# The stage ahead of gate and up: where the first weights are quantized, how keys and values are accumulated, and where the layer norm's mean is taken off

**Profiler page.** One profiled execution on the slowest core, in us unless ns is written; L12 is line 12 of the kernel. 1 busy time (PEld: TensorE's weight loads), 2 busy tenths in 40 slices (PEclk: granted clock), 3 DMA queues, 4 the chain that ended last, 5 costly groups with the idle time before them and its releaser, 6 DMA issues.

```text
span 1953.0 us, 22224 instructions; the slowest of 8 cores (1947.2 to 1953.0 us)
## 1 busy us (share of the span) xinstructions
PE 1549.2 (79%) x6824; PEld 693.0 (35%) x6824; DVE 1665.0 (85%) x1944; ACT 1103.3 (56%) x820; POOL 197.0 (10%) x164
## 2 busy tenths in 40 slices
PE   3879006999988999899989987999888878886760
PEld 2534002444433433344433333444333333332220
DVE  1363888999999999888999998789999989987758
ACT  3524224677666666667666666676666656644420
POOL 0000000000000000022000000220000002226670
PEclk8879558999999999999999999999999989997885
DMA  8701212443333333489533334995333339972104
GB/s 257 268 1 44 94 78 87 141 161 130 132 127 129 130 130 129 141 191 214 166 131 130 131 127 130 206 209 168 129 130 130 130 108 245 246 218 89 45 1 172
DMA packets 57573, 274.53 MB, mean 141 GB/s; under 512 B 6896, under 2 KB 7792, under 8 KB 32368
## 3 DMA queue, kind: packets, MB, share of 16 engines
q1 hardware_dynamic: 43632, 247.94, 37.9%
q0 software_dynamic: 13824, 25.17, 8.6%
HBM read 231.15 MB, written 41.94 MB: 140 GB/s over the span
## 4 chain that ended last, share of the span: by engine, by line
PE 35%; DVE 26%; issue 21%; ACT 9%; DMA 6%; SPq 1%; DVEq 1%; ACTq 0%; POOLq 0%; POOL 0%
PE bank L442 12%; PE bank L444 12%; PE bank L464 7%; ACT ABS L493 6%; DVE WQ L700 5%; DMA WST<-wdA 3%; DVE Y L692 3%; DVE ABS L644 2%; DVE Q L725 1%; DVE ABS L639 1%; DMA IQ<-xprev 1%; DVE INTER L750 1%; DVE Y L681 1%; PE bank L419 1%; PE bank L421 1%
## 5 line engine op out<-in xcount | busy, mean ns | idle before, releaser
L442 PE MATMUL bank<-XQ,WQ 128*128 128x512 bf16 x2048 | 788.2, 385 | 139.4 <-DVE WQ L700 91.5
L444 PE MATMUL bank<-XQ,WQ 128*128 128x512 bf16 x2048 | 788.2, 385 | 0.0
L496 ACT ACTIVATE WST<-WST 128x2048 bf16<-128x2048 uint16 x192 | 469.3, 2493 | 0.0
L681 DVE SCALAR_TENSOR_TENSOR Y<-WST,WINV 128x2048 f16<-128x2048 f32 x192 | 443.7, 2313 | 2.6 <-ACT WST L496 0.6
L493 ACT ACTIVATE ABS<-WST 128x2048 bf16<-128x2048 bf16 x192 | 363.2, 1901 | 25.0 <-DMA WST<-wdA 18.9
L464 PE MATMUL bank<-IQ,WQ 128*128 128x512 bf16 x1536 | 345.2, 386 | 40.2 <-DVE WQ L700 38.2
L442 PEld LDWEIGHTS bank<-XQ,WQ 128*128 128x128 bf16 x2048 | 202.6, 99 | 403.7 <-issue 175.2
L444 PEld LDWEIGHTS bank<-XQ,WQ 128*128 128x128 bf16 x2048 | 202.5, 99 | 242.0 <-issue 13.6
L504 ACT ACTIVATE INTER<-bank 128x512 f32<-128x512 f32 x128 | 76.4, 597 | 310.6 <-PE bank L444 300.3
L700 DVE TENSOR_TENSOR WQ<-Y,WEM 128x4096 bf16<-128x4096 f16 x96 | 220.8, 2300 | 22.8 <-DVE Y L692 21.1
L464 PEld LDWEIGHTS bank<-IQ,WQ 128*128 128x128 bf16 x1536 | 151.2, 99 | 230.2 <-issue 59.6
(11 more groups left out here) (116 smaller groups left out, 1103.6 us busy)
## 6 DMA issues: line engine op xcount, KB each, us to landing
WST<-wgA SPq DMA_DIRECT2D x64, 1024.0 KB, 5.8
WST<-wuA SPq DMA_DIRECT2D x64, 1024.0 KB, 4.9
WST<-wdA SPq DMA_DIRECT2D x64, 1024.0 KB, 6.8
resd<-YB POOLq DMA_DIRECT2D x54, 256.0 KB, 7.9
IQ<-xprev SPq DMA_DIRECT2D x16, 512.0 KB, 8.0
INTER<-xown SPq DMA_DIRECT2D x16, 512.0 KB, 16.0
resd<-INTER SPq DMA_DIRECT2D x16, 512.0 KB, 2.6
INTER<-resd SPq DMA_DIRECT2D x16, 512.0 KB, 12.0
```

The lines of the kernel that those rows point to most:

```text
L442: h.matmul(psG(n, hf)[:], wq[:, c * 128:(c + 1) * 128], xs, start=(c == 0), stop=(c == NC - 1))
L444: mm = h.matmul(psU(n, hf)[:], wq[:, 2048 + c * 128:2048 + (c + 1) * 128], xs, start=(c == 0), stop=(c == NC - 1))
L496: h.activation(lobf(wtile(v, i)), lo16(wtile(v, i)), Act.Copy, scale=STICKY).then_inc(w_stk, 1)
L681: h.scalar_tensor_tensor(Y16[:, i * 2048:(i + 1) * 2048].rearrange("p (c m) -> p c m", m=128), wtile(v, i).rearrange("p (c m) -> p c m", m ...
```

**Starting point.**

| what | value |
|---|---|
| median of 3 runs (lowest to highest) | 1957.96 us (1955.7 to 1967.89) |
| the profiled execution's own time, its span | 1954.54 us, 1953.0 us |
| spans of the 8 cores | 1947.2 to 1953.0 us |
| busy: TensorE (PE), VectorE (DVE), ScalarE (ACT) | 1549.2 us (79%), 1665.0 us (85%), 1103.3 us (56%) |
| chain that ended last: PE, DVE, issue, ACT, DMA | 35%, 26%, 21%, 9%, 6% |
| moved by DMA | 274.53 MB, mean 141 GB/s |

**Reference program.**

```python
# x: (4, 2048, 2048); D = 128; I = 8192
sigma = lambda a: elu(a) + 1
q, k, v = x @ w_q.T, x @ w_k.T, x @ w_v.T               # (b, s, 128)
memory = (sigma(q) @ M) / (sigma(q) @ z + eps)
num = einsum('bsd,bsde->bse', sigma(q), cumsum_s(sigma(k) outer v))
local = num / (einsum('bsd,bsd->bs', sigma(q), cumsum_s(sigma(k))) + eps)
x = layernorm(x + (g * memory + (1 - g) * local) @ w_o.T)
# mx: blocks of 32 share a power of two, elements rounded to a tiny float
lin = lambda a, w: mx_act(a) @ mx_weight(w).T
x = layernorm(x + lin(silu(lin(x, w_gate)) * lin(x, w_up), w_down))
```

**Change tried.**

- Units 0 and 1 are loaded in between the slots of `xprev`, and quantized while x loads; the attention's weights go into the still empty half of `INTER` instead. Unit 2 is quantized between the residual add and the normalization, up to its last step, which follows the quantization of x.
- The own rows' keys and values are accumulated slot by slot together with the queries (two chunks to a bank, cleared by a product with zeros) instead of chunk by chunk afterwards. ScalarE copies the values out.
- VectorE adds the 16 slots of x to `xsum` while they load. The output weights have their mean over the features taken off, and the mean of x is taken off in PSUM, by two more products into each bank of the residual add (`mhi` and `mlo`, the mean in two bf16 parts). The separate sum and subtraction of the mean fall away.
- x is quantized with the three steps of neighbouring slots interleaved, and three of the four halves of units 0 and 1 are multiplied slot by slot as `XQ` comes.

The diff, cut:

```diff
+                load_xp(2)
+                load_xp(3)
+                for i in range(2):
+                    load(0, i)
+                for c in range(4, 8):
+                    load_xp(c)
+                h.dma_start(out=wat[2], in_=wqA).then_inc(d_wat[2], 16)
+                h.dma_start(out=wat[3], in_=woA).then_inc(d_wat[3], 16)
+                for i in range(2):
+                    load(1, i)
+                for c in range(8, NC):
+                    load_xp(c)
                 for c in range(NC):
-                    h.dma_start(out=islot(c), in_=xown[c]).then_inc(d_xo[c], 16)
-                for v in range(2):
+                    h.wait_ge(xp_cast, c + 1)
+                    h.dma_start(out=islot(c), in_=xown[c]).then_inc(d_x[c], 16)
+                for v in range(2, 5):
                     for i in range(2):
                         load(v, i)
...
 # TensorE: projections of the own rows
                 for c in range(NC):
                     h.wait_ge(x_cast, c + 1)
...
-                for k in range(8):
-                    for c in range(NC):
-                        mm = h.matmul(bank[5 + k % 3][:, 0:256], XQ[:, c * T + k * 128:c * T + (k + 1) * 128],
-                                      wkv[:, c * 256:(c + 1) * 256], start=(c == 0), stop=(c == NC - 1))
-                    mm.then_inc(kv_mm, 1)
+                    for k in range(8):
+                        mm = h.matmul(kvbank(k), xbf(c)[:, k * 128:(k + 1) * 128], wkv[:, c * 256:(c + 1) * 256],
+                                      start=False, stop=(c == NC - 1 and k >= 4))
+                mm.then_inc(kv_mm, 1)
...
 # TensorE: residual add and sums
-                        h.matmul(ring[n % 4][:], wob[:, c * 128:(c + 1) * 128], obf[:, hf * HT:(hf + 1) * HT],
-                                 start=True, stop=True).then_inc(r_mm, 1)
+                        h.matmul(rbank[n % 4][:], wob[:, c * 128:(c + 1) * 128], obf[:, hf * HT:(hf + 1) * HT],
+                                 start=True, stop=False)
+                        h.matmul(rbank[n % 4][:], negb, mhi[hf], start=False, stop=False)
+                        h.matmul(rbank[n % 4][:], negb, mlo[hf], start=False, stop=True).then_inc(r_mm, 1)
...
-                        h.matmul(bank[1 + hf][:], onesh_s, ihalf(c, hf), start=(c == 0), stop=(c == NC - 1))
                         h.wait_ge(r_sq, n + 1)
-                        h.matmul(bank[3 + hf][:], onesh_s, lsq[n % 4], start=(c == 0),
+                        h.matmul(bank[1 + hf][:], onesh_s, lsq[n % 4], start=(c == 0),
                                  stop=(c == NC - 1)).then_inc(ln_sum, 1)
...
 # TensorE: the first two units
+                h.wait_ge(w_q, 2)
+                for c in range(NC):
+                    h.wait_ge(xq_o, c + 1)
+                    for n, hf in ((0, 0), (0, 1), (1, 0)):
+                        xs = XQ[:, c * T + hf * HT:c * T + (hf + 1) * HT]
+                        h.matmul(psG(n, hf)[:], WQ[n][:, c * 128:(c + 1) * 128], xs, start=(c == 0), stop=(c == NC - 1))
+                        mm = h.matmul(psU(n, hf)[:], WQ[n][:, 2048 + c * 128:2048 + (c + 1) * 128], xs,
+                                      start=(c == 0), stop=(c == NC - 1))
...
 # VectorE
+                tree(0)
+                quantize(0)
+                weight_mul(0)
...
+                tree(1)
+                quantize(1)
+                weight_mul(1)
                 (then the state from xprev, and:)
+                for c in range(1, NC):
+                    h.wait_ge(d_x[c], 32)
+                    for hf in range(2):
+                        acc_x = xsum[:, hf * HT:(hf + 1) * HT]
+                        h.tensor_tensor(acc_x, ihalf(0, hf) if c == 1 else acc_x, ihalf(c, hf), Alu.add).then_inc(x_add, 1)
...
+                tree(2)
+                quantize(2)
+                tree(3)
                 for hf in range(2):
...
-                            h.tensor_tensor(dst, dst, bank[1 + hf][:], Alu.subtract).then_inc(ln_cen, 1)
-                            h.wait_ge(ln_cen, n + 1)
                             h.tensor_tensor(dst, dst, rstd[hf], Alu.mult).then_inc(ln_nrm, 1)
...
-                for c in range(NC):
-                    inter_quant(c)
-                for v in range(1, NU + 2):
+                x_div(0)
+                for c in range(NC):
+                    if c > 0:
+                        x_mul(c - 1)
+                    x_clip(c)
+                    if c + 1 < NC:
+                        x_div(c + 1)
+                x_mul(NC - 1)
+                mul(0, 0)
+                weight_mul(2)
+                mul(0, 1)
+                mul(1, 0)
+                for v in range(3, NU + 2):
```

More of the change, by code:

```diff
@@ L134, in build_program @@
         YB = sb("YB", [128, 2 * HT])
[L135 to L138, removed]
+        IM = sb("IM", [128, 4 * T], BF16)
+        IABS, IRUN, IEM, IINV = (IM[:, i * T:(i + 1) * T] for i in range(4))
         Q8 = sb("Q8", [128, T], F8)
@@ L147, in build_program @@
         psP, psI = bank[6], bank[7]
+        kvbank = lambda k: bank[k % 4][:, (k // 4) * 256:(k // 4 + 1) * 256]
+        rbank = (bank[3], bank[4], bank[5], bank[7])
         islot = lambda t: INTER[:, t * T:(t + 1) * T]
@@ L174, in build_program @@
[L174 to L187, removed]
+        mwords = lambda a, n: IM[:, 2 * a:2 * (a + n)].bitcast(F32)
+        mhalfs = lambda a, n: IM[:, 2 * a:2 * a + n]
+        wat = [INTER[:, (8 + 2 * i) * T:(10 + 2 * i) * T] for i in range(4)]
+        xbf = lambda c: XQ[:, c * T:(c + 1) * T]
+        wkv, wqb, wob = IM, halfs(0, 2048), halfs(1024, 2048)
@@ new lines, in build_program @@
+        sqT, skT = words(2048, 1024), words(3072, 1024)
+        zeros = halfs(2048, 512)
+        skm = [words(4096 + 128 * k, 128) for k in range(8)]
+        v1m = [words(5120 + 130 * k, 129) for k in range(8)]
+        mzs = [words(6160 + 258 * i, 258) for i in range(2)]
+        psk = [words(6676 + 128 * i, 128) for i in range(2)]
+        pv1 = [words(6932 + 130 * i, 129) for i in range(2)]
+        xsum = words(6676, 1024)
+        wsum, wmean = words(7700, 1), words(7701, 1)
+        exq = [words(512 * i, 512) for i in range(2)]
@@ new lines, in build_program @@
+        obf = halfs(0, 1024)
+        msk = [mwords(128 * i, 128) for i in range(2)]
+        mout = mwords(256, 128)
+        obt = [mhalfs(384 + 64 * i, 128) for i in range(2)]
+        den, rec, rgs = mwords(512, 2), mwords(514, 2), mwords(516, 2)
+        mhi = [mhalfs(520 + 256 * i, 512) for i in range(2)]
+        mlo = [mhalfs(1032 + 256 * i, 512) for i in range(2)]
+        lsq = [words(a, 512) for a in (2048, 3072, 4096, 5120)]
+        rstd = [words(2560, 512), words(4608, 512)]
+        var = [words(3584, 512), words(5640, 512)]
@@ L191, in build_program @@
         identb = YB[:, 516:580].bitcast(BF16)
+        negb = YB[:, 580:644].bitcast(BF16)
+        pex = [YB[:, 644 + 128 * i:772 + 128 * i] for i in range(2)]
         acc = [words(512 * i, 512) for i in range(2)]
@@ L201, in build_program @@
         d_wat = [sem(f"d_wat{i}") for i in range(4)]
-        d_xp = [sem(f"d_xp{i}") for i in range(4)]
-        d_xo = [sem(f"d_xo{c}") for c in range(NC)]
+        d_x = [sem(f"d_x{c}") for c in range(NC)]
         d_w = [[sem(f"d_w{s}{i}") for i in range(2)] for s in range(2)]
@@ L301, in _ @@
                     h.dma_start(out=resd[c], in_=islot(c)).then_inc(d_spill, 16)
-                for v in range(3, NU):
+                for v in range(5, NU):
                     for i in range(2):
                         load(v, i)
-                    if v >= 4 and UNITS[v - 4][0] == "dn" and UNITS[v - 4][1] == NG - 2:
+                    if UNITS[v - 4][0] == "dn" and UNITS[v - 4][1] == NG - 2:
                         for j in (2 * UNITS[v - 4][2], 2 * UNITS[v - 4][2] + 1):
                             e = (NG - 2) * NC * 2 + 2 * j
-                            h.wait_ge(iq_y, NC + (NG - 1) * NC + j + 1)
+                            h.wait_ge(iq_y, (NG - 1) * NC + j + 1)
                             for k in (e, e + 1):
@@ L328, in perm_weights, with perm_x, perm_inter, clear_kv @@
                              start=True, stop=True).then_inc(w_perm, 1)
[L330 to L337, removed]
+                def perm_x(hf):
+                    h.wait_ge(x_run, (hf + 1) * (NC - 1))
+                    if hf > 0:
+                        h.wait_ge(x_max, hf)
+                    h.matmul(psI[:], swapb[:], IRUN[:, hf * HT:(hf + 1) * HT], start=True, stop=True).then_inc(x_perm, 1)
+                def perm_inter(g, hf):
+                    h.wait_ge(i_run, (g + 1) * (NC - 1))
+                    if hf > 0 or g > 0:
+                        h.wait_ge(i_max, 2 * g + hf)
                     h.matmul(psI[:], swapb[:], IRUN[:, hf * HT:(hf + 1) * HT], start=True, stop=True).then_inc(i_perm, 1)
+                def clear_kv():
+                    for k in range(4):
```

(216 more changed lines are left out.)

312 lines of the change are left out of this document (148 added, 164 removed).

**Predicted.** Up to 309 us the kernel was taken as a line of stages, each bound by one engine, with both engines busy behind it. 25 us added and 67 removed gave 42 won, from 1958 to 1916 us, range 1893 to 1943.

**After the run.** The kernel now needs 2.3% less time.

The changed kernel took 1917.07 us (median of 4 runs, 1912.88 to 1918.34) against 1957.18 us, a ratio of 0.9770 (95% interval 0.9744 to 0.9796). Measured again later, it gave 0.9755 (0.9715 to 0.9795).

The account below looks back on a forecast made before the run.

Parts of the forecast that it names:

- The sums: TensorE's two sums after the residual add: removing one of two equal sums takes away half of the 53 us, 26.
- The subtraction: In VectorE's normalization: removing 21.8 us of subtraction wins some 20 after the smaller maxima that replace the large ones.
- TensorE's products under the quantization: Ahead of the loop: 96 products of units 0 and 1 run under TensorE's 47.2 us wait for quantized slots, saving 21 us.
- VectorE's two units, left behind in the load: Two units' quantization moves into a load stretch where VectorE was busy 5.44 of 52 us, saving about 21 us.
- 16 us of load: At the front: two units' weights, 4.2 MB ahead of x, cost 16 us at 262 GB/s.
- both engines enter the loop further ahead: At the loop's start: VectorE and TensorE are both over nine tenths busy, so front gains last only if both lead.
- 18 us added up to the scan's end: Load, projection and scan: early weights, TensorE's pace per slot and four chunks' sigmas in the scan add 18 us in all.
- 7 us for the residual add's three products: Residual add: three products a bank instead of one; at granted clock 0.59 TensorE would pace it, some 7 us more.
- the way to 1979 us: TensorE's clock stays at 0.50 to 0.59 through projection, residual add and sums, ending near 1979 us; slower by over 1%: 0.04.
- The loop itself is unchanged.: The loop after the front: no term for it in the sum of 25 us added and 67 removed.

**Why the prediction was right, and which steps of it were not.**

Forecast was 1916 us, measured 1917.07; the direction and the main mechanism held, but the sum came out with errors that cancel: up to the scan's end it added 11.5 us too little, at the sums it removed 12.8 too little. All times of stages here are means of the 8 cores.

**The main cause.** The kernel in front of the loop is a line of stages, and the mean taken off in PSUM shortens two of them. With the mean put back alone the ratio rose from 0.977 to 0.992, two thirds of what was won (0.015 of 0.023), and 32.2 of the 48.3 us by which the changed kernel enters the loop earlier were gone.

**The sums, forecast as half of 53 us, 26 won.** They gave 38.8 us: from the last residual add to the first variance 55.0 us before, 16.2 after. This term was under-sized, because it counted TensorE's products and not what else stood ahead of the variance. One sum of half a slot takes TensorE 0.86 us, so before the change the sums of x and of its square advance by 1.72 us a half slot, and ScalarE's squares keep that pace, since each waits for sums four half slots back. Timeline of the kernel before (start, length in us, engine, line, operation; in brackets the idle time and who ended it): the variance (L859) waits for ScalarE's square of the mean (L590). In that engine's program this stands behind all 32 squares (L582), the second half's too, and behind the steps of the second weight unit (L493, L496), which come ahead of the last three squares.

```profile
182.05 0.63 ACT L582 ACTIVATE IQ<-INTER 128x512 f32<-128x512 f32 x1 [1.09 <-PE bank L421]
...
182.59 3.69 ACT L493 ACTIVATE ABS<-WST 128x2048 bf16<-128x2048 bf16 x2
...
186.19 4.80 ACT L496 ACTIVATE WST<-WST 128x2048 bf16<-128x2048 uint16 x2
...
190.85 1.65 ACT L582 ACTIVATE IQ<-INTER 128x512 f32<-128x512 f32 x3
...
192.40 0.58 ACT L590 ACTIVATE IQ<-bank 128x512 f32<-128x512 f32 x1
193.08 0.69 DVE L859 SCALAR_TENSOR_TENSOR IQ<-bank,IQ 128x512 f32<-128x512 f32 x1 [3.75 <-ACT IQ L590]
```

The change does three things here. It removes the sums of x, and with them the square of the mean, so that the variance waits for no step of ScalarE and only the first half's 16 sums, 13.8 us, come ahead of it. It lets 10 of the 32 squares follow the first half's root on ScalarE, and it puts the weight steps between earlier squares or behind the root. TensorE's timeline of the changed kernel shows the 16 sums: two records are one sum, so the first half ends with the sixth record of the last row, near 184.6 us.

```profile
169.82 4.45 PE L471 MATMUL bank<-IQ,YB 128*128 128x512 f32 x10
...
174.22 7.04 PE L471 MATMUL bank<-IQ,YB 128*128 128x512 f32 x16
...
181.80 7.10 PE L471 MATMUL bank<-IQ,YB 128*128 128x512 f32 x16 [0.55 <-ACT IQ L623]
```

The prediction saw the halved products and not ScalarE's order. With the mean put back, and the new order kept, the stretch was 33.6 us: the second sum and the mean's square were worth 17.4 of the 38.8 us, and the order of ScalarE's program the other 21.4. No run divides these 21.4; by estimate, ten squares at 1.72 us are 17.2 of them, and the weight steps some 4.7, since the last three squares at that pace would have let the mean's square start near 187.7 us and not at 192.4. With one sum the order is worth less: with all squares put back ahead of the root, the normalization began 27.8 us after the last residual add (cores 0 to 3), in the changed kernel measured beside it 21.7, root included.

Chain of waits of the changed kernel (start, length in us, what): VectorE, which quantizes unit 2 between the residual add and the variance (L968), is done within a microsecond of those sums, so neither alone holds the stage now.

```profile
177.71 2.29 DVE Y L797
180.10 1.24 DVE Y L803
...
182.57 1.23 DVE ABS L755
183.90 0.70 DVE ABS L760
184.69 0.44 DVE ABS L765
185.57 0.69 DVE IQ L968
186.35 3.36 DVE IQ L970
```

The Trainium skill, PSUM — Partial Sum Buffer, section Engine vs sequencer instructions, says that the queues of ScalarE, VectorE and GpSimd are strictly first in, first out. The timeline of the kernel before agrees: the square of the mean started at 192.40 us, behind the other half's squares.

**The subtraction, forecast as some 20 us.** Right: the normalization lost 21.6 us, and putting the mean back cost it 24.2, for a subtraction busy 21.8.

**TensorE's products under the quantization, forecast as 21 us.** Right: with all slots awaited first, unit 3 comes 18.7 us later, and TensorE's wait for the slots is 42.6 us again, for 18.3.

**VectorE's two units, left behind in the load, forecast as about as much.** The size came near: with the weights loaded and quantized late, the stretch from the first division of x to unit 3 took 83.2 us, with them early 66.4, so 16.8 are saved. But their price is as large: the early weights delay the own rows' casts by 17 us, and with the weights late the kernel took 1910.34 us, ratio 0.976, the same. The forecast counted 16 us of load among the costs, and did not see that the two cancel. Before the change the same stretch took 88.5 us, and 86.0 with all slots awaited first: undoing either part alone loses most of the 22.1 us, as the forecast had it when it asked that both engines enter the loop further ahead.

**18 us added up to the scan's end.** Under-sized: it was 29.5 us (115.3 to 144.8). With the early weights undone the scan ended 17.6 us earlier, near the 16 that the forecast gave them. With keys and values after the queries it ended 9.0 us earlier, and the kernel took 1900.98 us beside 1911.99 for the changed kernel on the same chip; the prediction took streaming for a small cost of TensorE's pace. With the mean put back it ended 3.2 us earlier: the mean's own preparation, which the sum left out. Streaming put both sets of products on the engine that already paced the projection, and put their sigmas behind all of it: TensorE idled 7.32 us ahead of the scan's first product. The Trainium skill, Perfetto Trace Analysis, section Optimization Strategy, says that where the busiest engine changes over time, interleaving the regimes may help. The trace agrees for VectorE's quantization with TensorE's products, worth 18.7 us; two sets of products on TensorE are no such pair.

**7 us for the residual add's three products, at a low clock.** The add's end moved 4.7 us more than the scan's, and 4.6 of that went with the mean put back. The granted clock in that stretch was 0.89, between the levels of 1.2 and 2.4 GHz, and not 0.59: the first products came 0.43 us apart, and from 151.7 us on 0.22. TensorE had been busy 19.04 of the 36 us before it at 0.75, and the clock stood at 1.00 in the sums behind it. So the way to 1979 us, a clock that stays low, did not come.

**"The loop itself is unchanged."** Its program is, its time was not: the lead of 49.3 us at unit 16, 7 more than the forecast 42, was 39.5 at the last unit. That the total came within about 1 us of the forecast is therefore luck. A second profile of the same kernel kept 47.1 of 50.2, so no part of the change is shown to cause the loss; what lengthens the stretches of down products in one execution and not in another was not settled.

**What to carry to other kernels.**

Price a stage by what stands ahead of its release in each engine's own program, not by its busiest engine alone: here the order of ScalarE's program held 21.4 us of the sums' stage and the removed products, with the mean's square, 17.4. Work moved into a load is paid for where its bytes delay the bytes behind them; here 17 us of delay bought 17 us. Interleaving paid here between two engines of which one idled (18.7 us), and cost 11 us where both sets of products ran on one engine and two others waited for the first set.

**What the runs showed of the hardware.**

One kernel, the changed one, gave two profiles whose loops differ by 6.7 us (the lead fell by 9.8 in one, 3.1 in the other), 5.7 of it in the stretches where down products, 2 MB of weights per unit and the accumulating stores run together. A difference of a few us between versions of this kernel's front is therefore better read from a milestone ahead of such a stretch than from the end.
